# Two adjacency blocks summed quarter by quarter, with later score stores and earlier splits, in a two-layer graph kernel

**Trace summary.** How to read it: one execution, slowest core, us unless ns; L and a number is a source line. 1 busy time by engine, 2 the same in 40 slices (tenths; PEclk the granted TensorE clock), 3 DMA queues, 4 the chain that set the end, 5 groups by cost and what they waited for, 6 DMA issues and landing times.

```text
span 351.8 us, 6502 instructions
## 1 busy us (share of the span) xinstructions
PE 337.8 (96%) x2460; PEld 319.8 (91%) x2460; DVE 274.2 (78%) x478; ACT 264.4 (75%) x364; POOL 58.8 (17%) x113
## 2 busy tenths in 40 slices
PE   8898999999999999998998999999999999999992
PEld 7898999999999999987987989899999899898892
DVE  3578988888888888786678658987669976688775
ACT  4668677888888873869889849988869998497630
POOL 1317133222322222220000001100003000020012
PEclk9999999999999999999999999999999999999999
DMA  7967333353375103344733311441302623111001
GB/s 237 360 226 238 122 121 122 120 150 130 133 115 197 60 1 126 115 91 75 156 106 115 119 60 61 160 143 60 119 2 92 208 76 105 61 62 60 2 15 45
DMA packets 13662, 40.14 MB, mean 114 GB/s; under 512 B 3392, under 2 KB 5568, under 8 KB 11968
## 3 DMA queue, kind: packets, MB, share of 16 engines
q1 hardware_dynamic: 13632, 39.74, 35.6%
HBM read 37.63 MB, written 2.11 MB: 113 GB/s over the span
## 4 chain that ended last, share of the span: by engine, by line
PE 70%; DVE 12%; DMA 10%; ACT 3%; issue 2%; POOL 1%; POOLq 0%; SPq 0%; ACTq 0%; DVEq 0%
PE e_acc L937 13%; PE e_acc L939 13%; PE e_acc L938 13%; PE agg L937 6%; PE agg L938 5%; PE agg L939 5%; DMA sl_scratch<-nodecols 3%; PE e_acc L933 3%; PE agg L933 3%; DMA rows<-adj_t 3%; DVE e_lo L781 2%; PE g_out L937 2%; PE g_out L939 2%; PE g_out L938 2%; DMA rows<-adj 2%
## 5 line engine op out<-in xcount | busy, mean ns | idle before, releaser
L939 PE MATMUL e_acc<-h_hi,e_lo 128*128 128x258 f32 x256 | 72.3, 282 | 0.0
L938 PE MATMUL e_acc<-h_lo,e_hi 128*128 128x258 f32 x256 | 72.3, 282 | 0.0
L937 PE MATMUL e_acc<-h_hi,e_hi 128*128 128x258 f32 x256 | 72.2, 282 | 0.0
L937 PE MATMUL e_acc<-x_hi,blk_hi 128*128 128x256 f32 x224 | 64.2, 286 | 0.0
L939 PE MATMUL e_acc<-x_hi,blk_lo 128*128 128x256 f32 x224 | 63.0, 281 | 0.0
L938 PE MATMUL e_acc<-x_lo,blk_hi 128*128 128x256 f32 x224 | 62.8, 280 | 0.0
L781 DVE TENSOR_TENSOR e_lo<-e,e_hi 128x1024 fp32r<-128x1024 f32 x32 | 39.1, 1223 | 20.5 <-ACT e_hi L525 20.4
L937 PE MATMUL agg<-ct_hi,x_hi 128*128 128x512 f32 x128 | 50.4, 394 | 2.4 <-DVE agg_lo L787 1.4
L939 PE MATMUL agg<-ct_hi,x_lo 128*128 128x512 f32 x128 | 50.1, 392 | 0.0
L938 PE MATMUL agg<-ct_lo,x_hi 128*128 128x512 f32 x128 | 50.1, 391 | 0.0
L938 PEld LDWEIGHTS e_acc<-h_lo,e_hi 128*128 128x128 f32 x256 | 48.4, 189 | 1.1
(11 more groups left out here) (125 smaller groups left out, 653.5 us busy)
## 6 DMA issues: line engine op xcount, KB each, us to landing
c<-adj_t SPq DMA_DIRECT2D x32, 512.0 KB, 3.3
rows<-adj SPq DMA_DIRECT2D x13, 1024.0 KB, 4.8
x<-x SPq DMA_DIRECT2D x3, 512.0 KB, 6.6
rows<-adj_t SPq DMA_DIRECT2D x3, 512.0 KB, 5.8
out<-z SPq DMA_DIRECT2D x3, 512.0 KB, 3.2
rows<-adj SPq DMA_DIRECT2D x2, 512.0 KB, 6.9
sl_rows<-sl_scratch SPq DMA_DIRECT2D x4, 256.0 KB, 5.7
w_f<-w_cat SPq DMA_DIRECT2D x1, 520.0 KB, 6.1
```

Source lines behind the costliest of these rows:

```text
L937: nc.tensor.matmul(dst, hi, mv_hi, start=start, stop=False)
L938: nc.tensor.matmul(dst, hi, mv_lo, start=False, stop=False)
L939: return nc.tensor.matmul(dst, lo, mv_hi, start=False, stop=stop)
```

**Starting point.**

| what | value |
|---|---|
| median of 3 runs | 354.05 us (353.63 to 354.07) |
| the profiled execution's time / its span | 353.63 us / 351.8 us |
| TensorE matmul busy | 337.8 us (96%) |
| VectorE / ScalarE busy | 274.2 us (78%) / 264.4 us (75%) |
| granted TensorE clock, mean | 0.998 |
| TensorE busy, 0 to 50 us / 60 to 155 us / 155 to 185 us | 45.4 / 95.0 / 29.0 us |
| TensorE busy, 185 to 330 us / 330 to 352 us | 143.6 / 14.8 us |
| first product that is no dummy | 5.75 us |
| turn(2, 1) on TensorE; first inc_product(2, 0) | 24.36 us; 30.07 us |
| load of c (512 KB), issue to landing | 3.3 us, median of 32 |

**Reference program.**

```python
mask = adj > 0
head = mask / sqrt(row_count(mask))
inc = adj + head
x = layernorm(x + (inc @ x) / row_sum(inc))             # first layer

h = x @ W_sa
scores = (h @ a_left)[:, None] + (h @ a_right)[None, :]
e = where(adj != 0, exp(-leaky_relu(scores, 0.01)), 0)
x_a = (e / (row_sum(e) + 1e-5)) @ h
x_b = adj @ (x @ W_g) + b_g
out = sigmoid(attn_a * x_a + attn_b * x_b)              # attn: two sigmoid gates per row
x = layernorm(x + out)                                  # second layer
```

**Change tried.** Blocks 0 and 1 are laid out together by quarters, and loaded and multiplied in the order (0, q), (1, q). The first quarter of block 0 comes in two pieces, split by VectorE alone. x is rounded in pieces of two tiles. Block 3 is loaded ahead of the weights `w_f`; the sums of `score_weights` are copied out of PSUM on their own. project_h(0) moves behind inc_product(2, 1), the first statistics and direct_sum(1) ahead of build_inc(3, 0). The stores of the last two groups of scores are issued at pairs 8 and 12 instead of 3 and 5. The split of column pair 4 and of the first `agg` moves forward. The last four projections go between the sums of the tail. The dummy transposes at the start are 15 instead of 20.

```diff
-            load_piece(0)
-            sp.dma_start(x1[:, 0:QT // 2, :], x[:, 0:QT // 2, :]).then_inc(x0_in, 16)
-            sp.dma_start(x1[:, QT // 2:QT, :], x[:, QT // 2:QT, :]).then_inc(x_in[0], 16)
-            load_piece(1)
-            load_x(1)
-            sp.wait_ge(direct_in[0], 16)
-            load_part(1, 0)
-            sp.wait_ge(x_in[0], 16)
-            load_part(0, 1)
-            load_x(2)
+            for i in range(2):
+                load_turned(0, i * QT * P // 2, (i + 1) * QT * P // 2, piece_in[i])
+                load_x(i * QT // 2, (i + 1) * QT // 2, x_piece_in[i])
+            load_turned(0, QT * P, TQ, turned_in[0])
+            load_turned(1, 0, TQ, turned_in[1])
+            sp.wait_ge(x_piece_in[0], 16)
+            load_x(QT, 2 * QT, x_in[1])
+            sp.wait_ge(x_piece_in[1], 16)
+            load_turned(2, 0, TQ, turned_in[2])
+            sp.wait_ge(turned_in[0], 16)
+            load_x(2 * QT, 3 * QT, x_in[2])
+            sp.wait_ge(turned_in[1], 16)
+            load_part(0)
             sp.wait_ge(x_in[1], 16)
+            load_part(1)
+            sp.wait_ge(turned_in[2], 16)
+            load_turned(3, 0, TQ, turned_in[3])
+            sp.wait_ge(x_in[2], 16)
+            load_x(3 * QT, NB, x_in[3])
+            sp.wait_ge(part_in[0], 16)
             sp.dma_start(wt[:, :, :], wt_sa).then_inc(wt_in, 16)
             sp.dma_start(a_col[:, :, :], a_cols).then_inc(a_in, 16)
-            load_part(2, 0)
-            sp.wait_ge(part_in[1][0], 16)
-            load_part(2, 1)
-            sp.wait_ge(part_in[0][1], 16)
-            load_x(3)
-            sp.wait_ge(x_in[2], 16)
-            load_part(1, 1)
-            sp.wait_ge(part_in[2][0], 16)
-            sp.dma_start(w_f[:, :, :], w_cat).then_inc(w_in, 16)
-            sp.wait_ge(part_in[2][1], 16)
+            sp.wait_ge(part_in[1], 16)
             for b in range(3, NB):
                 once(sp, rows_in, 16 * (b - 3))
                 if b < 5:
-                    sp.wait_ge(lo0_done[b - 3], NQ)
-                    sp.wait_ge(pos0_done[b - 3], NQ)
+
+                    for d in range(2):
+                        sp.wait_ge(lo0_done[d], 2 * (b - 2) - 1 + d)
+                        sp.wait_ge(pos0_done[d], 2 * (b - 2) - 1 + d)
                 else:
                     sp.wait_ge(inc_done, through(b - 3, 1))
                 sp.dma_start(rows[:, b % 3, :], adj_b[b]).then_inc(rows_in, 16)
                 if b == 3:
+                    sp.dma_start(w_f[:, :, :], w_cat).then_inc(w_in, 16)
...
             for m in range(NP):
                 load_pair(m)
-                if m == 3:
-                    store_left(2)
-                    spread_left(2)
-                if m == 5:
-                    store_left(3)
-                if m == 6:
-                    spread_left(3)
+
+                if m in (8, 12):
+                    store_left(m // 4)
+                if m in (10, 14):
+                    spread_left((m - 2) // 4)
...
+            def score_sums():
+                act.wait_ge(v_done, 1)
+                nc.scalar.copy(v_sum[:, :, :], ps_v.rearrange("p (k i) -> p k i", i=2)).then_inc(vsum_done, 1)
+
             def score_weights():
-                act.wait_ge(v_done, 1)
+                act.wait_ge(vsum_done, 1)
...
+            x_to_hi(0, 0)
+            x_to_hi(0, 1)
+            direct_hi(1, 0)
+            for q in range(1, 3):
+                for i in range(2):
+                    direct_hi(i, q)
+                for i in range(2):
+                    x_to_hi(q, i)
             half_count()
-            x_to_hi(3)
-            direct_hi(1, 2, 2)
+            for i in range(2):
+                direct_hi(i, 3)
+            for i in range(2):
+                x_to_hi(3, i)
+            split_hi(2, 0)
+            signs(3)
+            score_sums()
+            positives(3)
             score_weights()
-            split_hi(2, 0)
             split_hi(2, 1)
-            signs(3)
-            positives(3)
             signs(4)
             turned_x1_hi(0)
             for b in range(2, L):
...
                         signs(b + 2)
                 x1_to_hi(b - 2)
                 split_hi(b + 1, 0)
-                h_to_hi(b - 2)
+                if b > 2:
+                    h_to_hi(b - 2)
                 if b + 2 < NB:
                     positives(b + 2)
+                if b == 2:
+                    h_to_hi(0)
...
+            cols_hi(4)
             relus(2)
             exp_hi(1)
             exps(2)
 
             for m in range(NP):
                 g, kp = m // PG, m % PG
-                if m + 4 < NP - 1:
+                if 4 < m + 4 < NP - 1:
...
+                if m == 4:
+                    agg_to_hi(0)
                 if m + 3 < NP:
                     exps(m + 3)
                 if m == 4:
                     left_factors()
-                if kp == 4:
+                if kp == 4 and g > 0:
...
+            def piece_split(i):
+
+                t = slice(i * QT // 2, (i + 1) * QT // 2)
+                dve.wait_ge(piece_in[i], 16)
+                nc.vector.tensor_scalar(pos_tiles(0, 0)[:, i:i + 1, :],
+                                        both[:, t.start * P:t.stop * P].rearrange("p (t c) -> p t c", c=D),
+                                        0.0, None, ALU.is_gt).then_inc(piece_pos, 1)
+                nc.vector.tensor_copy(hi_0[0][:, t, :], turned_tiles(0, 0)[:, t, :]).then_inc(piece_hi, 1)
+                dve.wait_ge(piece_hi, i + 1)
+                nc.vector.tensor_tensor(lo_0[0][:, t, :], turned_tiles(0, 0)[:, t, :], hi_0[0][:, t, :].bitcast(F32),
+                                        ALU.subtract).then_inc(piece_lo, 1)
...
-            direct_pos(0, 0, 1)
-            direct_lo(0, 0, 1)
-            x_to_lo(0, QT)
-            direct_pos(0, 1, 1)
-            direct_lo(0, 1, 1)
+            piece_split(0)
+            piece_split(1)
+            x_to_lo(0, QT // 2)
+            x_to_lo(QT // 2, QT)
+            direct_pos(1, 0)
+            direct_lo(1, 0)
+            for b in range(2):
+                direct_pos(b, 1)
+            for b in range(2):
+                direct_lo(b, 1)
             x_to_lo(QT, 2 * QT)
-            direct_pos(1, 0, 2)
-            direct_lo(1, 0, 2)
-            direct_pos(0, 2, 2)
-            direct_lo(0, 2, 2)
+            for b in range(2):
+                direct_pos(b, 2)
+            for b in range(2):
+                direct_lo(b, 2)
             other_half_count()
+            for b in range(2):
+                direct_pos(b, 3)
             build_inc(2, 0)
+            for b in range(2):
+                direct_lo(b, 3)
+            build_inc(2, 1)
             x_to_lo(3 * QT, NB)
-            build_inc(2, 1)
             degree(2)
-            direct_pos(1, 2, 2)
-            direct_lo(1, 2, 2)
+            split_lo(2, 0)
             direct_count(0)
             direct_sum(0)
             degree_inverse(2)
-            split_lo(2, 0)
             layer_norm_stats(0)
             layer_norm_moments(0)
+            direct_count(1)
             split_lo(2, 1)
             normed(0)
-            direct_count(1)
+            direct_sum(1)
+            layer_norm_stats(1)
+            layer_norm_moments(1)
             build_inc(3, 0)
-            direct_sum(1)
             turned_x1_lo(0)
             for b in range(2, L):
                 if b > 2:
...
                 if b > 2:
                     residual(b - 1)
                 degree(b + 1)
-                layer_norm_stats(b - 1)
+                if b > 2:
+                    layer_norm_stats(b - 1)
                 degree_inverse(b + 1)
-                layer_norm_moments(b - 1)
+                if b > 2:
+                    layer_norm_moments(b - 1)
...
+            cols_lo(4)
...
+                if m == 4:
+                    agg_to_lo(0)
...
+                t0, pieces = q * QT, b == 0 and q == 0
+                first, second, four = [slice(t0, t0 + QT // 2), slice(t0 + QT // 2, t0 + QT), slice(t0, t0 + QT)]
+                if pieces:
+                    order = [(k, t) for t in (first, second) for k in ("ph", "hh", "lh")]
+                else:
+                    order = [("hh", first), ("hh", second), ("ph", four), ("lh", four)]
+                for kind, tiles in order + [("pl", four), ("hl", four)]:
+                    i = (tiles.start - t0) // (QT // 2)
+                    if pieces and kind == "ph":
+                        pe.wait_ge(piece_pos, i + 1)
+                        pe.wait_ge(xhi_piece[q][i], 1)
+                    if pieces and kind == "hh":
+                        pe.wait_ge(piece_hi, i + 1)
...
-            keep_busy(20)
+            keep_busy(15)
             pe.wait_ge(x_pad, 3)
-            direct_products(0, 0)
-            direct_products(0, 1)
-            direct_products(1, 0)
-            direct_products(1, 1)
-            direct_products(0, 2)
+            for q in range(NQ - 1):
```

(179 more changed lines are left out.)

**Forecast.** TensorE was taken to bound the kernel, busy 337.8 of 351.8 us. Opening, middle and end gains gave 354.05 - 1.0 - 1.4 - 0.7 = 351.0, stated as 351.1 us, range 349.3 to 353.2.

**Outcome.** Run time went up by 1.7%.

| | before | after |
|---|---|---|
| median | 353.84 us (353.18 to 354.07, 4 runs) | 359.54 us (358.85 to 365.65, 4 runs) |
| ratio, 95% interval | | 1.0166 (1.0131 to 1.0201) |
| the profiled execution's time / its span | 353.63 / 351.8 us | 360.01 / 358.2 us |
| TensorE busy | 337.8 us | 341.6 us |

A forecast was written before the change was run, and what follows sets the result against it.

The forecast's parts named there:

- stand for 2 to 3 us at turn(3, 0): Opening: TensorE waits 2 to 3 us because direct_sum(1), 1.6 us, and statistics, 1.3 us, precede build_inc(3, 0); turn(2, 1) also later.
- a gain of 1.0 us: Opening: the net time won there after new waiting, 1.0 us.
- a late build_inc(3, 0), by 4 us: Strongest way to a slower kernel: inc(3, 0) 4 us late for turn(3, 0), ending near 354.8 us; slower had chance 0.07.
- a second delay of 2 us: Same slower case, in the middle: ct_lo(5) comes 2 us late for its agg_pair.
- the sooner start: Opening: two-tile pieces and 15 dummy transposes let the first product start about 0.6 us sooner than 5.75 us.
- the wait for x_hi: Start: 1.4 us of TensorE waits on the first products; about 1 us expected to stay, for x's second quarter.
- 1.5 us for xt_lo: Opening: TensorE's 1.5 us wait before project_h(0) goes, by moving that call behind inc_product(2, 1).
- 1.4 and 0.7 us: Net gains: 1.4 us in the middle (ct_lo, agg_lo), 0.7 us at the end (agg_lo, nb_part).
- the fear that cols_hi(5) would come too late: Middle: with cols_hi(4) further forward, ScalarE may stand for c until about 161 us, then be late with cols_hi(5).

**Why the prediction was wrong.**

The prediction said 351.1 us, faster by 3 us; measured were 359.54 us, slower by 5.7 us (ratio 1.0166, 1.0131 to 1.0201).

**The main cause.** turn(3, 0), the transposes of block 3 on TensorE, came 6.9 us later than before, at 40.07 instead of 33.15 us. TensorE stood idle for 1.25 and 5.03 us ahead of it, and then worked at 1.2 GHz (granted clock 0.50) until about 45 us, which cost another 2.2 us. Two orders together make `inc` of block 3 late. First, the rounded weights w_hi are ready at 30.5 instead of 23.7 us: TensorE multiplies the score sums that go into them at 26.18 instead of 19.74 us, and ScalarE then counts block 3 (1.9 us) ahead of them. GpSimd, whose own order is unchanged, has the two subtractions for w_lo (2.58 us) ahead of rstd of block 0 and of the scales of blocks 3 and 1; the scale of block 3 is ready at 35.0 instead of 31.8 us. Second, VectorE now has the sum and the statistics of block 1 ahead of `inc` of block 3. With GpSimd's order changed alone the ratio was 1.0149, with VectorE's order put back alone 1.0117, with both 1.0064 (1.0039 to 1.0089). Each alone leaves the other standing; the two together account for 1.0 of the 1.7 points. That TensorE's and ScalarE's new orders make w_hi late is read from the traces; no run changed them.

**The step that failed.** The prediction let TensorE stand for 2 to 3 us at turn(3, 0) and made the opening a gain of 1.0 us. For that wait it counted only VectorE's added calls, the sum and the statistics of block 1 ahead of `inc` of block 3. It named neither w_hi nor GpSimd, whose calls the diff leaves where they were, and the measured wait was 5.03 us, behind one of 1.25 us. It even named a late build_inc(3, 0), by 4 us, as the way to a slower kernel, and gave it too little weight: that case, with a second delay of 2 us, was to end at 354.8 us, and slower had a chance of 0.07. It counted no lower clock after a long wait, 2.2 us. The gain of 1.0 us doesn't follow from its own terms either: 0.6 us for the sooner start, 0.4 us off the wait for x_hi and 1.5 us for xt_lo make 2.5 us, and 2 to 3 us of new waiting leave between 0.5 us won and 0.5 us lost.

**What it had right in the opening.** The first product came 0.5 us sooner (5.24 against 5.75 us; 0.6 was said). A wait of about 1 us stayed: 1.40 us, though for the second piece of x's first quarter and not for x's second quarter. The wait for xt_lo in front of project_h(0), 1.5 us, went. The 1.4 us of waits for x_hi that it put at the first products stood at 10.04 us (1.09 us) and at 21.01 us (0.33 us).

**The middle and the end.** Said were 1.4 and 0.7 us, 2.1 together. The kernel before with only the later stores of scores, the two earlier splits and the last projections between the sums had a ratio of 0.9953 (0.9915 to 0.9991), 1.65 us. The waits for ct_lo (1.0 us) and agg_lo (1.4 us) are gone, and the fear that cols_hi(5) would come too late didn't come true: the changed kernel has no TensorE wait there. The end gives 0.9 us back, because VectorE's work on the last blocks is now what TensorE's last product finds unfinished.

**Still open.** With both orders changed and w_lo made by VectorE the ratio was 1.0031 (0.9993 to 1.0070), with the later parts alone 0.9953: some 2.7 us (0.78% of 352) of the opening's cost aren't won back. In these two traces, from one chip, turn(3, 1), the second half of block 3, starts at 40.08 against 39.42 us, turn_x1(15), the last transposes of x, at 155.25 against 154.03, and the last product at 345.19 against 342.98. The first still has waits of 0.76 us at turn(3, 0) and of 1.05 us for the normed rows of block 1, where the transposes of the second half of block 2 come at 28.95 instead of 24.09 us, and on VectorE their split, normed(0), which writes the normed rows of block 0, and `inc` of block 3 stand behind one another. Moving these transposes or the score sums back on TensorE wasn't tried. Between turn(3, 1) and turn_x1(15) the loss is spread evenly: each of twelve blocks takes 8.44 us in the changed kernel and in this one (8.47 with both orders alone) against 8.40 us before the change and with the later parts alone, so that every kernel with the new opening takes 115.2 us or more there and every one with the old 114.6; no wait in the traces accounts for that. The last 1.0 us comes behind turn_x1(15), and a longer wait for nb_part (1.4 against 1.2 us) is 0.2 of it.

**What to carry to other kernels.**

When a call is moved on one engine, follow what it releases on every other engine, above all in the queues that the diff doesn't touch: an unchanged order is only good for the arrival times it was made for. Two late inputs of one instruction hide each other, so a fix of one shows little until the other is fixed too; test both alone and together. And take waiting at the end of a kernel as won only if the engine that finishes behind it has time left.

**What the runs showed of the hardware.**

**GpSimd and VectorE hold each other up.** While GpSimd made w_lo (30.75 to 33.35 us) and then x1_lo (to 35.02 us), in the run with both orders changed VectorE's normed, which scales a block's rows, took 0.98 us instead of 0.40 and build_inc 2.30 us instead of 1.28; with w_lo gone from GpSimd both were short again. GpSimd was held up too: this x1_lo, which began while build_inc still ran, took 1.53 us instead of 0.72. The build_inc that began at 32.13 us ended 1.08 us after w_lo did, as if it had stood until then. split_lo, the rest of a turned block, with one input in PSUM, took 1.23 us beside w_lo, no longer than elsewhere. The Trainium skill, SBUF — State Buffer, Terms, says of the port pair that the two engines share that it is an exclusive lock held for the full instruction and that "the loser **fully blocks**". By that rule 1.28 us of work with 1.22 us of w_lo left to run would take 2.50; the trace has 2.30 and agrees to within 0.2 us.

**A long wait costs a second time.** In the changed kernel TensorE stood idle from 35.0 to 40.07 us; its granted clock was 1.00 up to 38 us, 0.50 from 39 to 45, and 1.00 again from 46. With VectorE's order alone put back, after idle times of 1.60 and 1.35 us with two short transposes between them, turn(3, 0) also took 1.97 us; with both orders changed, after 0.41 and 1.79 us, it took 1.12. The Trainium skill, TensorE: Matmul & The Clock Gate, HAM oscillation — how this bites in real kernels, tells of kernels whose waits for data bring the clock to half again and again, so that each burst starts slow; the trace agrees, for one wait.

**The granted clock isn't always the rate.** From 8 to 11 us the run with GpSimd's order changed shows a granted clock of 1.00, yet 17 products, where the run with VectorE's order put back shows 27; TensorE is busy throughout in both:

```profile
8.00:11.00 3.00, 3.00 (x17) 3.00 (x17) 3.00 (x7) 2.25 (x5) 0.00 (x0) 1.00 0.99 356
```

```profile
8.00:11.00 3.00, 3.00 (x27) 3.00 (x26) 3.00 (x7) 2.27 (x5) 0.00 (x0) 1.00 1.00 380
```

The run with both orders shows 0.95 from about 6 us on, yet from 47 to 110 us it has 538 products, where the changed kernel had 540 at 1.00, and a block takes it 8.47 us against 8.44. In a stretch without waits and with the same work, the count of products is the surer reading.
